# Weighted sums over visits: accumulated by tile in PSUM, one addition per group, weighing on GpSimd

## The chip, the cores and the metric

The kernel runs on one core of a Trainium2 chip. Times are device microseconds (us) of one execution. Its engines are TensorE (PE, with PEld for its weight loads), VectorE (DVE), ScalarE (ACT), GpSimd (POOL) and SyncE (SP), each with its own queue; a "q" behind the name (DVEq) is the engine's sequencer, which waits, computes addresses and issues.

## The reference

Four graph layers over 6250 nodes of 128 features and 100000 edges sorted by destination, each followed by a residual and a layer norm. The change touches the second one, an attention layer:

```
x_l, x_r = x @ Wl + bl, x @ Wr + br                    # 4 heads of 32 features
m     = leaky_relu(x_l[src] + x_r[dst] + e, 0.2)        # e: edge weight times We
alpha = einsum("ehc,hc->eh", m, att)
aexp  = exp(alpha - segment_max(alpha, dst)[dst])
out   = segment_sum(x_l[src] * aexp / segment_sum(aexp, dst)[dst], dst) + bias
```

Each node also has an edge to itself, whose weight is the largest weight of the edges that come to it.

## The kernel before, in words

Nodes lie in 49 tiles of 128 (TILES). The sorted edges lie in chunks of 128, and a pair of a chunk and a tile that it reaches is a visit: 832 of them (VISITS), about 17 to a tile, in 104 groups (GROUPS) of eight (U), run as 26 rounds (ROUNDS) of four (RING). `tiles_row` holds each visit's tile number, `relA` each edge's place in that tile.

The attention layer goes over all groups twice. The **first pass** (from L807, L1215, L536, L634) gathers x_l rows by GpSimd's indirect DMAs (L541) into a ring of four buffers `msg`, stores them to `gathered` (L445) and computes the scores into `ext`: 9 numbers a visit and edge, four weights, four maxima and the largest weight. Between the passes the maxima are found, the scores shifted, a sum buffer is zeroed (L1321) and ScalarE takes the exponentials (L642). The **second pass** is the stage that is changed:

- SyncE reads `gathered` back into the ring (`read_back`, L450 to L455), a buffer when the matmuls that used it are done (`s_mm`).
- VectorE (`sum_round`, L1344) goes over the groups. For a group it loads eight tile numbers into registers (`registers`, L1349, whose load is at L365), waits for the group's matmuls, and then, for each of the eight visits, adds that visit's 137 sums (128 features and 9 numbers, GW) from PSUM to its tile's place in `accG` in SBUF (L1358). Between these additions it prepares the group after the next, in quarters: `matrices` (L1329) builds one-hot matrices of edge to node, and `weigh` copies the nine numbers beside the features (L1335) and multiplies the features by their head's weight (L1336).
- TensorE (L838 to L845) takes eight matmuls a group, each one-hot matrix by its 137 columns (L844), each into a place of its own; two sets of eight places (`gsum`) are used in turn.

After the last addition VectorE divides, adds the self edge and normalizes (L1376 to L1405). ScalarE and GpSimd have no work in the stage. GpSimd's queue then goes on to `column_rows` (L544), gathers of the last layer; ScalarE's to a second exponential (L644); SyncE's to the strips of the third layer (L461).

The order on each engine is that of its program; engines meet by semaphores alone: `s_back` (a buffer is read back), `s_oh` (one-hot matrices built), `s_msgs` (weighed), `s_mm` (matmuls of a group done), `s_add` (additions done). Long before, SyncE copies the tile numbers into `tiles_row` (L416) and VectorE waits for that at L1163, before the first layer.

The core of the stage on VectorE, of the kernel before:

```python
for u, t in enumerate(tiles):
    dve.wait_ge(s_add, g8 + (U * (GROUPS + j) + u + ADD0))
    part = accG[:, bass.ds(t * GW, GW)]
    dve.tensor_tensor(part, part, gsum(j % 2, u), ALU.add).then_inc(s_add, 1)
```

Of the kernel before, what the change touches and what calls it, by code (L numbers as in the profile page):

```python
# [5 lines left out]
ALU = mybir.AluOpType  # L6
# [10 lines left out]
P = 128  # L17
U = 8
# [17 lines left out]
def build(nc, x, src, dst, edge_weight, W1, b1, W2, b2, W3, b3, gWl, gbl, gWr, gbr, gWe, gatt, gbias,  # L36
# [28 lines left out]
    with ctx:  # L65
        def sb(name, shape, dt=F32):
            return ctx.enter_context(nc.sbuf_tensor(name, shape, dt))
# [4 lines left out]
        def sem(name):  # L72
            return ctx.enter_context(nc.semaphore(name))
# [29 lines left out]
        GW = D + EXT  # L103
        EXT0 = -(-TILES * GW // 64) * 64
        QB = 2 * 7 * P
# [14 lines left out]
        wA = sb("wA", [P, VP])  # L120
        tiles_row = sb("tiles_row", [1, VP], I32)
        tvT = sb("tvT", [VT, P], I32)
# [75 lines left out]
        s_exp = sem("s_exp")  # L198
        s_msgs = sem("s_msgs")
        s_out = sem("s_out")  # L200
        block = ctx.enter_context(nc.Block())
# [48 lines left out]
        Y = big[:, TW:2 * TW].rearrange("p (t f) -> p t f", f=D)  # L250
        accG = big[:, 0:TILES * GW]
        ext = big[:, EXT0:EXT0 + VISITS * EXT].rearrange("p (v a) -> p v a", a=EXT)
        diag = work[:, 0:2 * U * P].rearrange("p (b u f) -> p b u f", b=2, f=P)
# [3 lines left out]

        def gsum(h, u):
            return banks[:, 4 * h + u // 3, (u % 3) * GW:(u % 3 + 1) * GW]

# [58 lines left out]
        def go(name):  # L319
            return GO.index(name) + 1  # L320
# [62 lines left out]
        def _(sp):  # L383
# [31 lines left out]
            for g in range(VT):  # L415
                sp.dma_start(tiles_row[0:1, g * P:(g + 1) * P], tvT[g:g + 1, :]).then_inc(s_tv, 16)  # L416

# [61 lines left out]
        def _(pool):  # L479
# [56 lines left out]
            with pool.Fori(0, ROUNDS) as i:  # L536
                for j in range(RING):
                    pool.wait_ge(s_staged, i * RING + (j + 1))
                    pool.sem_inc(s_pass, 1)
                    for u in range(U):  # L540
                        pool.indirect_dma_start(msg[:, j, u, :], None, tab[0][:, :],  # L541
                                                bass.IndirectOffsetOnAxis(ap=stage[:, j * U + u:j * U + u + 1].bitcast(U32), axis=0)).then_inc(s_gath[j], 16)

            def column_rows(r):  # L544
                pool.wait_ge(s_tab, stored(("x3", "h3")[r]))
                pool.wait_ge(s_pe, BATCH[f"unmap 4 {NB - 1}" if r == 0 else f"mean 0 {NB - 1}"] + 1)
                for t in range(CT):
                    pool.indirect_dma_start(V[:, t, :], None, tab[1 + r][:, :],  # L548
                                            bass.IndirectOffsetOnAxis(ap=nodei[:, t:t + 1].bitcast(U32), axis=0)).then_inc(s_xcol[t // BT], 16)
# [6 lines left out]
        def _(act):  # L556
# [84 lines left out]
            act.wait_ge(s_go, go("shifted"))  # L641
            act.activation(ext[:, :, 0:H], ext[:, :, 0:H], ACT.Exp).then_inc(s_exp, 1)  # L642
            act.wait_ge(s_go, go("self shifted"))
            act.activation(c12, c12, ACT.Exp).then_inc(s_exp, 1)  # L644
# [31 lines left out]
        def _(pe):  # L676
# [161 lines left out]
            with pe.Fori(0, ROUNDS) as i:  # L838
                for j in range(RING):
                    pe.wait_ge(s_oh, i * RING + (GROUPS + 1 + j + 1))  # L840
                    pe.wait_ge(s_add, i * (RING * U) + (U * (GROUPS + j) + ADD0 - U))
                    pe.wait_ge(s_msgs, i * RING + (j + 1))
                    for u in range(U):
                        last = pe.matmul(gsum(j % 2, u), oh[:, j % 2, u, :], rows_of[:, j, u, :], start=True, stop=True)  # L844
                    last.then_inc(s_mm, 1)  # L845
            pe.wait_ge(s_add, U * GROUPS * 2 + ADD0)

# [41 lines left out]
        def _(dve):  # L889
# [3 lines left out]
            def link(ins):  # L893
                n_chain[0] += 1
                ins.then_inc(s_chain, 1)
                dve.wait_ge(s_chain, n_chain[0])
# [16 lines left out]
            def over(a, n=TILES):  # L913
                return a.rearrange("p (o f) -> p o f", o=1).to_broadcast([P, n, a.shape[1]])
# [12 lines left out]

            dve.sem_inc(s_add, ADD0)
            dve.memset(work[:, 2048:2048 + NC // 2], 0.0).then_inc(s_none, 1)
            dve.wait_ge(s_const, CONSTS)  # L930
# [231 lines left out]
            dve.wait_ge(s_xin, 32)  # L1162
            dve.wait_ge(s_tv, 16 * VT)  # L1163
            dve.wait_ge(s_w, 16 * 23)
# [155 lines left out]
            link(dve.tensor_scalar(ext[:, :, 0:H], ext[:, :, 0:H], 0.0, None, ALU.min))  # L1320
            link(dve.memset(accG, 0.0))  # L1321
            reached("shifted")
# [4 lines left out]

            def matrices(first, n, j, u0):
                return dve.tensor_tensor(oh[:, j % 2, u0:u0 + n, :], over(iota_f[:, 0:P], n),  # L1329
                                         relA[:, first].rearrange("p (u o) -> p u o", o=1).to_broadcast([P, n, P]), ALU.is_equal)  # L1330

            def weigh(first, n, j, u0):
                m = msg[:, j, u0:u0 + n, :].rearrange("p u (h c) -> p u h c", h=H)
                w = ext[:, first, 0:H].rearrange("p u (h o) -> p u h o", o=1).to_broadcast([P, n, H, HC])
                dve.tensor_copy(rows_of[:, j, u0:u0 + n, D:GW], ext[:, first, :])  # L1335
                return dve.tensor_tensor(m, m, w, ALU.mult)  # L1336

            for j in range(2):
                dve.wait_ge(s_mm, GROUPS + RING)
                matrices(slice(j * U, (j + 1) * U), U, j, 0).then_inc(s_oh, 1)  # L1340
                dve.wait_ge(s_back[j], 16)
                weigh(slice(j * U, (j + 1) * U), U, j, 0).then_inc(s_msgs, 1)

            def sum_round(i, last):  # L1344

                g8 = i * (RING * U)
                for j in range(RING):
                    more = not (last and j >= RING - 2)
                    tiles = registers(mybir.EngineType.DVE, tiles_row, g8 + j * U, U, TILES - 1)  # L1349

                    dve.wait_ge(s_mm, i * RING + (GROUPS + j + 1 + RING))
                    if more:
                        dve.wait_ge(s_back[(j + 2) % RING], i * 16 + 16 + 16 * (j >= RING - 2))
                    for u, t in enumerate(tiles):

                        dve.wait_ge(s_add, g8 + (U * (GROUPS + j) + u + ADD0))
                        part = accG[:, bass.ds(t * GW, GW)]
                        dve.tensor_tensor(part, part, gsum(j % 2, u), ALU.add).then_inc(s_add, 1)  # L1358
                        if more:
                            u0 = u // 2 * 2  # L1360
                            first = bass.ds(g8 + ((j + 2) * U + u0), 2)
                            if u % 2 == 0:
                                made, s_made = matrices(first, 2, j, u0), s_oh
                            else:
                                made, s_made = weigh(first, 2, (j + 2) % RING, u0), s_msgs
                            if u >= U - 2:
                                made.then_inc(s_made, 1)

# [3 lines left out]
            dve.sem_inc(s_oh, 1)  # L1372
            dve.wait_ge(s_add, U * GROUPS * 2 + ADD0)

# [97 lines left out]
```

## Time and profile before

| | |
|---|---|
| time, median of 3 runs | 5916.75 us (5915.93 to 5918.79) |
| profiled execution: its time | 5908.38 us |
| profiled execution: its span, first to last instruction | 5906.6 us |
| mean granted TensorE clock | 0.774 |
| busy: PE, PEld, DVE | 3654.8, 3434.3, 3224.2 us |
| busy: POOL, ACT | 2743.5, 1466.5 us |
| largest group | L772, dense matmuls, 2099.6 us |
| one-hot matmuls of the second pass, L844 | 325.3 us |
| additions of the second pass, L1358 | 242.0 us |
| one-hot builds and multiplications, L1329 and L1336 | 172.9 and 173.2 us |

Busy times are of the whole span of one engine; engines work beside each other, so they don't add up to the span. A group's line gives line, engine and operation, what it writes and reads, the count, its busy time and the mean of one instruction in ns, and the engine's idle time just before, with what ended it. A timeline line gives start and length in us. The granted clock is a share of full speed: 1.00 and 0.50 are TensorE's two levels.

### The profile page before, as it was taken

The page shows a single profiled execution, that of the slowest core. Times are in us where ns is not written, and L with a number is a line of the kernel's source. Part 1 is how long each engine was busy: PE and PEld are TensorE (multiplying, and loading weights), DVE is VectorE, ACT ScalarE, POOL GpSimd, SP SyncE. Part 2 cuts the span into 40 slices and gives each one's busy share as a digit, 9 for nine tenths or more (in the row PEclk, how much of TensorE's full clock was granted, in tenths as well). Part 3 has the DMA queues.
Part 4 walks back from the last instruction along what each step waited for, and adds up shares of the span by engine and source line. Part 5 has one row for each costly group of instructions (what it writes and reads, how often), then busy time and mean ns, then how long its engine had stood idle before and what let it go on. Part 6 is the DMA issues. An engine that isn't in the chain of part 4 may idle for free.

```text
span 5906.6 us, 77122 instructions
## 1 busy us (share of the span) xinstructions
PE 3654.8 (62%) x25853; PEld 3434.3 (58%) x25854; DVE 3224.2 (55%) x5968; ACT 1466.5 (25%) x2147; POOL 2743.5 (46%) x2556
## 2 busy tenths in 40 slices
PE   0924000039999998455555551555539999889897
PEld 0623000039999998344444441455439979889797
DVE  8735000024444545577777777888874434544445
ACT  0000000025455454001101010000045435545455
POOL 0477777777787777777777770000000000030300
PEclk9955555569999999655555555777769999989998
DMA  9990000038588583233333331333228538578685
GB/s 379 412 371 1 0 0 0 0 114 266 187 254 267 169 270 119 74 94 98 98 95 98 95 97 35 92 117 103 79 96 266 184 110 266 188 257 268 226 267 167
DMA packets 550299, 927.58 MB, mean 157 GB/s; under 512 B 98579, under 2 KB 339817, under 8 KB 537366
## 3 DMA queue, kind: packets, MB, share of 16 engines
q1 hardware_dynamic: 454626, 698.30, 37.3%
q10 hardware_dynamic: 14260, 162.21, 6.7%
q0 software_dynamic: 81152, 63.62, 4.6%
q8 instruction: 160, 2.62, 0.2%
q14 instruction: 101, 0.83, 0.0%
HBM read 692.09 MB, written 231.77 MB: 156 GB/s over the span
## 4 chain that ended last, share of the span: by engine, by line
POOL 42%; PE 22%; issue 16%; DVE 12%; ACTq 3%; DVEq 2%; DMA 2%; ACT 1%; POOLq 0%; SPq 0%
PE banks L772 19%; POOL cells_b L533 15%; POOL cells L516 13%; POOL work L541 12%; ACTq L611 3%; DVE big L1358 3%; PE banks L707 2%; DVE work L1335 1%; DVE V L1118 1%; DVE work L1329 1%; DMA cells<-work 1%; DVE work L1336 1%; ACT X L566 1%; DVE Z L1141 1%; DVEq L365 1%
## 5 line engine op out<-in xcount | busy, mean ns | idle before, releaser
L772 PE MATMUL banks<-rows,wides 128*128 128x256 f32 x17150 | 2099.6, 285 | 839.1 <-ACT wides L591 767.7
L772 PEld LDWEIGHTS banks<-rows,wides 128*128 128x128 f32 x17150 | 2077.7, 193 | 860.7 <-issue 766.6
L1109 DVE CAST wides<-big 128x768 fp32r<-128x768 f16 (+1 forms) x1380 | 811.1, 592 | 1857.7 <-PE banks L772 1112.7
L591 ACT CAST wides<-big 128x768 fp32r<-128x768 f16 x1380 | 1147.9, 833 | 1673.0 <-PE banks L772 926.1
L533 POOL DMA_INDIRECT cells_b<-queue_i x784 | 907.4, 1157 | 241.0 <-issue 238.6
L548 POOL DMA_INDIRECT V<-tab,nodei x100 | 116.8, 1168 | 1929.5 <-DMA tab<-X 1622.5
L541 POOL DMA_INDIRECT work<-tab,stage x832 | 880.1, 1058 | 253.5 <-issue 251.1
L516 POOL DMA_INDIRECT cells<-big x784 | 796.8, 1016 | 298.9 <-issue 238.6
L811 PE MATMUL banks<-ident,work 128*128 128x128 f32 x832 | 193.3, 408 | 459.6 <-DVE work L1209 459.6
L844 PE MATMUL banks<-work 128*128 128x137 f32 x1664 | 325.3, 370 | 240.2 <-DVE work L1336 240.2
L817 PE MATMUL banks<-V,work 128*128 x1664 | 386.7, 426 | 133.4 <-ACT work L640 133.4
L817 PEld LDWEIGHTS banks<-V,work 128*128 128x128 f32 x1664 | 358.8, 327 | 173.0 <-issue 173.0
L844 PEld LDWEIGHTS banks<-work 128*128 128x128 f32 x1664 | 299.7, 266 | 266.0 <-DVE work L1336 266.0
L811 PEld LDWEIGHTS banks<-ident,work 128*128 128x128 f32 x832 | 153.4, 212 | 487.5 <-DVE work L1209 487.5
L640 ACT COPY work<-banks 128x1024 f32<-128x1024 f32 x104 | 105.3, 1012 | 1058.5 <-PE banks L811 1058.5
L1358 DVE TENSOR_TENSOR big<-big,banks 128x137 f32 x832 | 242.0, 291 | 60.8 <-issue 56.8
L1222 DVE TENSOR_TENSOR Z<-banks,work 128x1024 f32<-128x1024 f32 x104 | 127.3, 1225 | 232.9 <-DMA work<-tab,stage 232.9
L1329 DVE TENSOR_TENSOR work<-iota_f,relA 128x256 f32<-128x256 f32 (+1 forms) x410 | 172.9, 422 | 3.5 <-ACT big L642 3.5
L1336 DVE TENSOR_TENSOR work<-work,big 128x256 f32<-128x256 f32 (+1 forms) x410 | 173.2, 422 | 0.0
L726 PE MATMUL banks<-work 128*128 128x100 f16 x784 | 153.5, 367 | 1.8 <-DVE work L1036 1.8
L750 PE MATMUL banks<-work 128*128 128x50 f16 x784 | 90.4, 278 | 103.1 <-DVE work L1081 103.1
L1209 DVE TENSOR_TENSOR work<-iota_f,relA 128x1024 f32<-128x1024 f32 x105 | 128.5, 1225 | 41.8 <-DVE big L1232 41.6
(291 smaller groups left out, 3151.7 us busy)
## 6 DMA issues: line engine op xcount, KB each, us to landing
big<-cells SPq DMA_DIRECT2D x490, 416.0 KB, 4.0
big<-cells SPq DMA_DIRECT2D x490, 384.0 KB, 3.8
big<-cells_b SPq DMA_DIRECT2D x300, 384.0 KB, 3.8
cells_b<-work ACTq DMA_DIRECT2D x50, 1600.0 KB
cells<-work ACTq DMA_DIRECT2D x49, 1600.0 KB
gathered<-work SPq DMA_DIRECT2D x104, 512.0 KB, 3.6
work<-gathered SPq DMA_DIRECT2D x104, 512.0 KB, 4.2
big<-cells_b SPq DMA_DIRECT2D x100, 416.0 KB, 4.4
```

Of the source, the lines that this page charges most:

```text
L516: pool.indirect_dma_start(cells[:, :], bass.IndirectOffsetOnAxis(ap=cell_i[:, c:c + 1].bitcast(U32), axis=0), count16[:, c:c + 1], None).t ...
L533: pool.indirect_dma_start(cells_b[:, :], bass.IndirectOffsetOnAxis(ap=queue_i[:, b % 2, u:u + 1].bitcast(U32), axis=0), queue_i[:, b % 2, ...
L541: pool.indirect_dma_start(msg[:, j, u, :], None, tab[0][:, :], bass.IndirectOffsetOnAxis(ap=stage[:, j * U + u:j * U + u + 1].bitcast(U32) ...
L591: act.copy(wides[:, 2 * m % QUEUE, 0:SPLIT * P], halves[:, m % HALVES, 0:SPLIT * P]).then_inc(s_widea, 1)
L772: last = pe.matmul(banks[:, j % 8, i % 2 * 256:i % 2 * 256 + 256], wides[:, q % QUEUE, at * P:(at + 1) * P], rows2[:, s, :], start=(s == 0 ...
L811: last = pe.transpose(pm[:, j % 2, u * P:(u + 1) * P], oh[:, j % 2, u, :], ident[:, :])
L817: last = pe.matmul(ps[:, j % 2, u, :], diag[:, j % 2, u, :], Vf[:, bass.ds(t * P, P)], start=True, stop=True)
L844: last = pe.matmul(gsum(j % 2, u), oh[:, j % 2, u, :], rows_of[:, j, u, :], start=True, stop=True)
L1109: dve.tensor_copy(wides[:, (2 * m + 1) % QUEUE, 0:(tiles - SPLIT) * P], halves[:, m % HALVES, SPLIT * P:tiles * P]).then_inc(s_wided, 1)
L1329: return dve.tensor_tensor(oh[:, j % 2, u0:u0 + n, :], over(iota_f[:, 0:P], n), relA[:, first].rearrange("p (u o) -> p u o", o=1).to_broad ...
L1336: return dve.tensor_tensor(m, m, w, ALU.mult)
L1358: dve.tensor_tensor(part, part, gsum(j % 2, u), ALU.add).then_inc(s_add, 1)
```

## The change

The second pass is shared out anew. TensorE adds a visit's sums onto the place of its tile, counted from the tile of the group's first visit: nine places (ACROSS) of 137 columns, three to a bank, in two sets (`gslots`) used in turn. The places are read from a second row of numbers, `slots_row`, which SyncE fills with seven more DMAs and VectorE turns into column offsets ahead of the first layer. ScalarE writes zeros over the set that is to be used next, once its sums are added. VectorE keeps the one-hot builds, now one of 128x1024 a group, and adds the nine places in one instruction of 128x1233 to nine neighbouring tiles of the sum buffer, which gets eight tiles more. GpSimd copies the nine numbers and multiplies the features, in a loop of its own. Two semaphores are new: `s_sum` (a group's addition done) and `s_clear` (a set zeroed).

```diff
+        ACROSS = U + 1
+        tile_rows = sb("tile_rows", [64, VP], I32)
+        tiles_row, slots_row = tile_rows[0:1, :], tile_rows[32:33, :]
+        accP = big[:, 0:(TILES + ACROSS - 1) * GW]
-        def gsum(h, u):
-            return banks[:, 4 * h + u // 3, (u % 3) * GW:(u % 3 + 1) * GW]
+        gsums = [banks[:, 4 * h:4 * h + 3, :].rearrange("p b n -> p (b n)") for h in range(2)]
+        gslots = [banks[:, 4 * h:4 * h + 3, 0:3 * GW] for h in range(2)]
...
# SyncE
-                sp.dma_start(tiles_row[0:1, g * P:(g + 1) * P], tvT[g:g + 1, :]).then_inc(s_tv, 16)
+                for row in (tiles_row, slots_row):
+                    sp.dma_start(row[:, g * P:(g + 1) * P], tvT[g:g + 1, :]).then_inc(s_tv, 16)
...
# GpSimd, behind the first pass
+            pool.wait_ge(s_exp, 1)
+            with pool.Fori(0, ROUNDS) as i:
+                for j in range(RING):
+                    of_group = bass.ds(i * (RING * U) + j * U, U)
+                    m = msg[:, j, :, :].rearrange("p u (h c) -> p u h c", h=H)
+                    by_head = ext[:, of_group, 0:H].rearrange("p u (h o) -> p u h o", o=1).to_broadcast([P, U, H, HC])
+                    pool.wait_ge(s_back[j], i * 16 + 16)
+                    pool.tensor_copy(rows_of[:, j, :, D:GW], ext[:, of_group, :]).then_inc(s_msgs, 1)
+                    pool.tensor_tensor(m, m, by_head, ALU.mult).then_inc(s_msgs, 1)
...
# ScalarE, behind the exponentials
+            with act.Fori(0, ROUNDS) as i:
+                for j in range(RING):
+                    act.wait_ge(s_sum, i * RING + (j + 1))
+                    act.copy(gslots[j % 2], zeros[:, 0:1].rearrange("p (a b) -> p a b", b=1).to_broadcast([P, 3, 3 * GW])).then_inc(s_clear, 1)
...
# TensorE
+                    slots = registers(mybir.EngineType.PE, slots_row, i * (RING * U) + j * U, U, (U - 1) * GW + 2 * (512 - 3 * GW))
                     pe.wait_ge(s_oh, i * RING + (GROUPS + 1 + j + 1))
-                    pe.wait_ge(s_add, i * (RING * U) + (U * (GROUPS + j) + ADD0 - U))
-                    pe.wait_ge(s_msgs, i * RING + (j + 1))
-                    for u in range(U):
-                        last = pe.matmul(gsum(j % 2, u), oh[:, j % 2, u, :], rows_of[:, j, u, :], start=True, stop=True)
+                    pe.wait_ge(s_clear, i * RING + (j + 1))
+                    pe.wait_ge(s_msgs, i * (2 * RING) + (2 * j + 2))
+                    for u, slot in enumerate(slots):
+                        last = pe.matmul(gsums[j % 2][:, bass.ds(slot, GW)], oh[:, j % 2, u, :], rows_of[:, j, u, :], start=False, stop=False, skip_group_check=True)
                     last.then_inc(s_mm, 1)
...
# VectorE, ahead of the first layer
+            link(dve.tensor_copy(tile_no, slots_row))
+            link(dve.tensor_tensor(grouped(slot_no), grouped(tile_no), grouped(tile_no)[:, :, 0:1].to_broadcast([1, VP // U, U]), ALU.subtract))
+            link(dve.tensor_scalar(bank_of, slot_no, 2.5, None, ALU.is_gt))
+            link(dve.scalar_tensor_tensor(out=bank_of, in0=slot_no, scalar=5.5, in1=bank_of, op0=ALU.is_gt, op1=ALU.add))
+            link(dve.tensor_scalar(bank_of, bank_of, float(512 - 3 * GW), None, ALU.mult))
+            link(dve.scalar_tensor_tensor(out=slot_no, in0=slot_no, scalar=float(GW), in1=bank_of, op0=ALU.mult, op1=ALU.add))
+            link(dve.tensor_copy(slots_row, slot_no))
...
# VectorE, second pass
-            link(dve.memset(accG, 0.0))
+            link(dve.memset(accP, 0.0))
...
+            def matrices(first, j):
+                dve.tensor_tensor(oh[:, j % 2, :, :], over(iota_f[:, 0:P], U),
+                                  relA[:, first].rearrange("p (u o) -> p u o", o=1).to_broadcast([P, U, P]), ALU.is_equal).then_inc(s_oh, 1)
...
-                    tiles = registers(mybir.EngineType.DVE, tiles_row, g8 + j * U, U, TILES - 1)
+                    (t,) = registers(mybir.EngineType.DVE, tiles_row, g8 + j * U, 1, TILES - 1)
                     dve.wait_ge(s_mm, i * RING + (GROUPS + j + 1 + RING))
-                    for u, t in enumerate(tiles):
-                        dve.wait_ge(s_add, g8 + (U * (GROUPS + j) + u + ADD0))
-                        part = accG[:, bass.ds(t * GW, GW)]
-                        dve.tensor_tensor(part, part, gsum(j % 2, u), ALU.add).then_inc(s_add, 1)
...
+                    if not (last and j >= RING - 2):
+                        matrices(bass.ds(g8 + (j + 2) * U, U), j)
+                    dve.wait_ge(s_sum, i * RING + (j + 2))
+                    part = accP[:, bass.ds(t * GW, ACROSS * GW)].rearrange("p (b n) -> p b n", b=3)
+                    dve.tensor_tensor(part, part, gslots[j % 2], ALU.add).then_inc(s_sum, 1)
```

## Rows read from the trace of the kernel before

**Rows 1.** The page's chain that ended last, by engine, shares of the span

```profile
POOL 42%; PE 22%; issue 16%; DVE 12%; ACTq 3%; DVEq 2%; DMA 2%; ACT 1%; POOLq 0%; SPq 0%
```

**Rows 2.** Timeline of VectorE, begin, one turn and end of the stage

```profile
3719.57 1.23 DVE L1329 TENSOR_TENSOR work<-iota_f,relA 128x1024 f32<-128x1024 f32 x1 [3.54 <-ACT big L642]
...
3906.69 0.30 DVE L1358 TENSOR_TENSOR big<-big,banks 128x137 f32 x1 [0.47 <-issue]
...
4274.23 6.69 DVE L1381 TENSOR_TENSOR big<-big,brow 128x6272 f32<-128x6272 f32 x1
```

**Rows 3.** Busy time by stretch: PE, PEld, DVE, ACT, POOL, clock, DMA

```profile
3727.00:4274.00 547.00, 320.55 (x1640) 294.94 (x1638) 487.43 (x2054) 0.00 (x0) 0.00 (x0) 0.76 0.35 102
```

**Rows 4.** Groups by line and form, 3714 to 4275 us

```profile
L844 PE MATMUL banks<-work 128*128 128x137 f32 x1664 | 325.3, 370 | 240.2 <-DVE work L1336 240.2
...
L1358 DVE TENSOR_TENSOR big<-big,banks 128x137 f32 x832 | 242.0, 291 | 60.8 <-issue 56.8 <-PE banks L844 1.2 <-DVE big L1358 0.5
L1336 DVE TENSOR_TENSOR work<-work,big 128x256 f32<-128x256 f32 x408 | 170.8, 419 | 0.0
L1329 DVE TENSOR_TENSOR work<-iota_f,relA 128x256 f32<-128x256 f32 x408 | 170.5, 418 | 0.0
L1335 DVE COPY work<-big 128x18 f32 x400 | 67.3, 168 | 0.0
...
L1321 DVE MEMSET big<- 128x6713 f32 x1 | 5.7, 5653 | 1.5 <-issue 1.5
```

**Rows 5.** Timeline of the first pass, 3003 to 3009 us

```profile
3003.37 1.23 DVE L1209 TENSOR_TENSOR work<-iota_f,relA 128x1024 f32<-128x1024 f32 x1 [0.66 <-DVE big L1232]
3003.80 1.61 POOL L541 DMA_INDIRECT work<-tab,stage  x1 [0.30 <-issue]
...
3005.07 1.22 DVE L1222 TENSOR_TENSOR Z<-banks,work 128x1024 f32<-128x1024 f32 x1 [0.48 <-DMA work<-tab,stage]
...
3005.72 0.94 POOL L541 DMA_INDIRECT work<-tab,stage  x1 [0.30 <-issue]
...
3006.66 1.01 ACT L640 COPY work<-banks 128x1024 f32<-128x1024 f32 x1 [10.81 <-PE banks L811]
...
3007.90 2.29 PE L817 MATMUL banks<-V,work 128*128 x9 [1.28 <-ACT work L640]
```

**Rows 6.** Groups by line: VectorE with an operand in PSUM, ScalarE's copies

```profile
L1222 DVE TENSOR_TENSOR Z<-banks,work 128x1024 f32<-128x1024 f32 x104 | 127.3, 1225 | 232.9 <-DMA work<-tab,stage 232.9
...
L640 ACT COPY work<-banks 128x1024 f32<-128x1024 f32 x104 | 105.3, 1012 | 1058.5 <-PE banks L811 1058.5
...
L575 ACT COPY V<-banks 128x896 f32<-128x896 f32 x42 | 38.1, 906 | 173.5 <-PE banks L707 91.1 <-PE banks L694 82.4
```

**Rows 7.** PE's timeline, two groups; stretches within each (clock before the last two)

```profile
3901.07 4.02 PE L844 MATMUL banks<-work 128*128 128x137 f32 x16 [2.27 <-DVE work L1336]
...
3911.49 2.14 PE L844 MATMUL banks<-work 128*128 128x137 f32 x16 [1.36 <-DVE work L1336]
...
3902.00:3903.00 1.00, 1.00 (x6) 1.00 (x6) 1.00 (x6) 0.00 (x0) 0.00 (x0) 0.50 0.50 149
...
3912.00:3913.00 1.00, 1.00 (x11) 1.00 (x10) 1.00 (x5) 0.00 (x0) 0.00 (x0) 1.00 0.84 238
```

**Rows 8.** Lines 365 and 1163 (ns, starts in us); VectorE's wait thereafter

```profile
L365 PEldq TENSOR_LOAD <-tiles_row x104: 587/592/785, 2385.9 to 3549.0; - x104
...
L1163 DVEq EVENT_SEMAPHORE  x1: 21/21/21, 516.3 to 516.3; - x1
...
DVE wides L1109 <- DMA big<-cells: 742.0, 3, 740.4
```

**Rows 9.** Groups by line of GpSimd

```profile
L500 POOL CAST identr<-ident 128x128 fp32r<-128x128 f32 x1 | 0.3, 291 | 0.1
...
L488 POOL MEMSET zeros<- 128x128 f32 x1 | 0.2, 242 | 0.0
...
L489 POOL MEMSET epsb<- 128x1 f32 x1 | 0.1, 137 | 0.0
```

More of the change, by code:

```diff
@@ L103, in build @@
         GW = D + EXT
-        EXT0 = -(-TILES * GW // 64) * 64
+        ACROSS = U + 1
+        EXT0 = -(-(TILES + ACROSS - 1) * GW // 64) * 64
         QB = 2 * 7 * P
@@ L120, in build @@
         wA = sb("wA", [P, VP])
-        tiles_row = sb("tiles_row", [1, VP], I32)
+        tile_rows = sb("tile_rows", [64, VP], I32)
+        tiles_row, slots_row = tile_rows[0:1, :], tile_rows[32:33, :]
         tvT = sb("tvT", [VT, P], I32)
@@ L199, in build @@
         s_msgs = sem("s_msgs")
+        s_sum = sem("s_sum")
+        s_clear = sem("s_clear")
         s_out = sem("s_out")
@@ L839, in _ @@
                 for j in range(RING):
+                    slots = registers(mybir.EngineType.PE, slots_row, i * (RING * U) + j * U, U, (U - 1) * GW + 2 * (512 - 3 * GW))
                     pe.wait_ge(s_oh, i * RING + (GROUPS + 1 + j + 1))
-                    pe.wait_ge(s_add, i * (RING * U) + (U * (GROUPS + j) + ADD0 - U))
-                    pe.wait_ge(s_msgs, i * RING + (j + 1))
-                    for u in range(U):
-                        last = pe.matmul(gsum(j % 2, u), oh[:, j % 2, u, :], rows_of[:, j, u, :], start=True, stop=True)
+                    pe.wait_ge(s_clear, i * RING + (j + 1))
+                    pe.wait_ge(s_msgs, i * (2 * RING) + (2 * j + 2))
+                    for u, slot in enumerate(slots):
+                        last = pe.matmul(gsums[j % 2][:, bass.ds(slot, GW)], oh[:, j % 2, u, :], rows_of[:, j, u, :], start=False, stop=False, skip_group_check=True)
                     last.then_inc(s_mm, 1)
-            pe.wait_ge(s_add, U * GROUPS * 2 + ADD0)
+            pe.wait_ge(s_sum, GROUPS + 2)
             turns("turn X", lambda t: X[:, t, :], "x2")
@@ L928, in _ @@
             dve.sem_inc(s_add, ADD0)
+            dve.sem_inc(s_sum, 2)
             dve.memset(work[:, 2048:2048 + NC // 2], 0.0).then_inc(s_none, 1)
@@ L1162, in _ @@
             dve.wait_ge(s_xin, 32)
-            dve.wait_ge(s_tv, 16 * VT)
+            dve.wait_ge(s_tv, 32 * VT)
+            tile_no, slot_no, bank_of = [Zf[32:33, k * VP:(k + 1) * VP] for k in range(3)]
+            grouped = lambda a: a.rearrange("p (g u) -> p g u", u=U)
+            link(dve.tensor_copy(tile_no, slots_row))
[5 more added lines that the diff above has]
+            link(dve.tensor_copy(slots_row, slot_no))
             dve.wait_ge(s_w, 16 * 23)
@@ L1326, in _ @@
             dve.wait_ge(s_oh, GROUPS + 1)
[L1328 to L1336, printed above, removed]
+            def matrices(first, j):
+                dve.tensor_tensor(oh[:, j % 2, :, :], over(iota_f[:, 0:P], U),
+                                  relA[:, first].rearrange("p (u o) -> p u o", o=1).to_broadcast([P, U, P]), ALU.is_equal).then_inc(s_oh, 1)
             for j in range(2):
                 dve.wait_ge(s_mm, GROUPS + RING)
-                matrices(slice(j * U, (j + 1) * U), U, j, 0).then_inc(s_oh, 1)
-                dve.wait_ge(s_back[j], 16)
-                weigh(slice(j * U, (j + 1) * U), U, j, 0).then_inc(s_msgs, 1)
+                matrices(slice(j * U, (j + 1) * U), j)
             def sum_round(i, last):
@@ L1347, in sum_round @@
                 for j in range(RING):
-                    more = not (last and j >= RING - 2)
-                    tiles = registers(mybir.EngineType.DVE, tiles_row, g8 + j * U, U, TILES - 1)
+                    (t,) = registers(mybir.EngineType.DVE, tiles_row, g8 + j * U, 1, TILES - 1)
                     dve.wait_ge(s_mm, i * RING + (GROUPS + j + 1 + RING))
-                    if more:
-                        dve.wait_ge(s_back[(j + 2) % RING], i * 16 + 16 + 16 * (j >= RING - 2))
-                    for u, t in enumerate(tiles):
-                        dve.wait_ge(s_add, g8 + (U * (GROUPS + j) + u + ADD0))
-                        part = accG[:, bass.ds(t * GW, GW)]
-                        dve.tensor_tensor(part, part, gsum(j % 2, u), ALU.add).then_inc(s_add, 1)
[L1359 to L1367, printed above, removed]
+                    if not (last and j >= RING - 2):
[3 more added lines that the diff above has]
+                    dve.tensor_tensor(part, part, gslots[j % 2], ALU.add).then_inc(s_sum, 1)
             with dve.Fori(0, ROUNDS - 1) as i:
@@ L1372, in _ @@
             dve.sem_inc(s_oh, 1)
-            dve.wait_ge(s_add, U * GROUPS * 2 + ADD0)
+            dve.wait_ge(s_sum, GROUPS + 2)
             aG = accG.rearrange("p (t a) -> p t a", a=GW)
```

## The prediction

> **What bounds the kernel now.** The page comes first. Its chain [rows 1] gives GpSimd and its DMA issues 42% and TensorE 22%; VectorE is 12%: over the whole span it is no bound. But stages have bounds of their own, and the change touches one, the weighted sums, so I read it by itself. It runs from the first one-hot matrices, started at 3719.57, to the end of the last addition, where the next line starts at 4274.23 [rows 2]: 554.7 us for 104 groups, 5.27 us a group in the loop. In 547 us of it VectorE is busy 487, TensorE 321, ScalarE and GpSimd nothing at all [rows 3]. Split by form [rows 4], a group on VectorE is 8 additions of 291 ns (2.33 us), 4 one-hot builds of 418 (1.67), 4 copies of 168 (0.67) and 4 multiplications of 419 (1.68), 6.35 us by the sum of the rows; neighbours overlap at their ends, and the turn is 5.27, of which 0.47 is an idle gap, marked issue, while eight tile numbers are loaded into registers [rows 2]. TensorE waits 240 us for VectorE's multiplications; VectorE waits for TensorE once, for 1.2 us [rows 4]. So the stage is bound by VectorE, and what is taken off VectorE is gained until another chain is longer. The rest of the kernel follows the stage in a straight line (the next VectorE line starts as the last addition ends) and moves with it.
>
> **What replaces it, per group.** Four engines share the work.
>
> VectorE keeps one one-hot build of 128x1024, 1.23 us by the same operation in the first pass [rows 5], and one addition of 128x1233 with one operand in PSUM. For that the row is L1222, 1225 ns for 1024 columns, and L1358, 291 for 137 [rows 4, 6]: 1.05 ns a column, so 1.44 us. Its register load shrinks from eight values to one and can run while the 1.44 us addition works: nothing. Without that cover it is under the 0.47 us seen now, and the port below has more slack than that. VectorE alone would need 2.7 us.
>
> ScalarE zeroes 128x1233 of PSUM. Its copies take 1012 ns for 1024 columns and 906 for 896 [rows 6], 0.83 ns a column: 1.19 us. Those rows read PSUM and write SBUF; a copy the other way isn't in the trace. Below I allow 0.3 us less, above twice the price; taken as the row.
>
> TensorE does the same eight matmuls, into places read from registers. A group took 4.02 us while the granted clock was 0.50 and 2.14 where it was 1.00 [rows 7], its two levels being 1.2 and 2.4 GHz. Adding onto what lies in PSUM instead of starting anew I price at nothing: bounds are zero and the price of one more matmul a group, 0.25. The eight slot numbers cost a load of 0.59 us and some register arithmetic on TensorE's sequencer [rows 8], which runs ahead while earlier matmuls work; uncovered it would add 0.6 us to the chain below, which still stays under the port.
>
> GpSimd is the unknown. It copies 128x72 and multiplies 128x1024 by a broadcast, two inputs. The trace has only small operations [rows 9]: a memset of 128x1 takes 137 ns, of 128x128 242, a cast of 128x128, one read and one write, 291. So a written stream costs 0.83 ns a column and a copying pair 1.2. The copy is 0.14 + 72 x 1.2 = 0.22 us. For the multiplication: if the second input is free, 0.14 + 1024 x 1.2 = 1.37 us; if it is one more stream at 0.83, 0.14 + 1024 x 2.03 = 2.2; if each input costs a cast's pair, 2.6; if the write comes on top of that, 3.45. I take 2.2, since a second input has to be fetched and 0.83 is the one stream price seen, and keep 1.4 and 3.45 for the range. The Trainium skill (GPSIMD Engine Reference, Elementwise — side-by-side cycle accounting) measures 4497 ns for a two-input addition of 2048 columns and advises VectorE for this; half of it would be 2.25 and the sum below would rise by 5 us.
>
> **Do GpSimd and VectorE get in each other's way?** In the first pass they ran together, and the rows tell [rows 5]. GpSimd's instruction at 3003.80 starts in the middle of the one-hot build at 3003.37, whose inputs both lie in SBUF; it takes 1.61 us and ends 0.81 after the build. The next, at 3005.72, starts in the middle of L1222, one of whose inputs is in PSUM, and takes 0.94. So a one-hot build holds GpSimd up to its end, an addition out of PSUM doesn't. The Trainium skill (SBUF — State Buffer, Who interferes with whom) has it as a rule: a VectorE instruction with two SBUF inputs and a GpSimd one that reads SBUF share a read interface, and the later waits out the earlier, in either order. These rows agree for one order; the other order isn't shown there.
>
> Taken as such a turn, build, copy and multiplication follow one another: 1.22 + 0.22 + 2.2, and 0.1 for each of two hand-overs (the idle time before L500, rows 9): **3.84 us a group**.
>
> The other limit is a loop over two groups, as there are two sets of PSUM places and of one-hot matrices: matmuls end, build 1.22, addition 1.44, zeroing 1.19, matmuls 2.14, with hand-overs of 0.1, 0.05 and 0.23 (VectorE to TensorE 3004.60 to 3004.65, ScalarE to TensorE 3007.67 to 3007.90, rows 5): 6.3 us for two, **3.15 us a group** at the full clock. At the half clock it is 8.2, 4.1 a group. I take the full clock: in this stage TensorE rose to it although it had idled 1.4 us before [rows 7], and at the half clock a turn of 3.84 would leave it no idle time at all. So the port decides, at 3.84.
>
> **The sum**, against the profiled execution (span 5906.6, time 5908.38). Group loop 104 x 3.84 = 399.4. After the last matmuls' inputs come matmuls and the last addition, 2.14 + 1.44 and hand-overs, 4.0. The memset grows from 6713 to 7809 columns at 5653/6713 ns [rows 4]: 0.9. Together 404.3 for 554.7: 150.4 us less, 5758 for this execution. It was 8.4 us under the median of the runs shown, 5916.75; from that I forecast **5766**.
>
> **Moved or added elsewhere, at nothing.** Seven more DMAs on SP bring the tile numbers to a second row, and seven chained VectorE operations on 896 columns (1.1 us each by L1222) turn them into places, some 8 us. VectorE reaches that point at 516 us and afterwards waits 740 us for the scattered matrix [rows 8]; without that cover 8 us. SP's next work, the strips, stands behind the same scatter. GpSimd's new loop is queued between the first pass and a gather much later, ScalarE's between two exponentials; both engines do nothing in this stage now [rows 3]. Behind GpSimd's wait for a read-back stands only its next group. The read-backs keep their release, a group's matmuls, and four buffers: the first reader of one idles 0.0 us now [rows 4]; at 3.84 a group the four last 15.4 us instead of 21. If they came late, GpSimd would be the one to wait.
>
> **Rivals.** (1) The port is no obstacle, or the multiplication costs under 1.5 us. Then the two-group loop decides: 3.2 a group, 333 + 4.9, a gain of 217: 5700. For it: GpSimd's delays in the first pass were short. Chance 0.2. (2) TensorE stays at the half clock, as it was for half of this stage (0.76 in the mean, rows 3): 4.1 a group, 5793; where each build also waits out most of a multiplication, 4.8, 5866. Against: see above. 0.12. (3) The multiplication costs 2.6 to 3.45: 4.25 to 5.1 a group, 5808 to 5896. 0.08. (4) Slower: GpSimd's multiplication by a broadcast over rows 137 apart falls out of any price seen. Now a group is 5.27 us, so from (554.7 - 4.9)/104 = 5.29, a multiplication of 3.65 us, GpSimd makes it slower; at 5.1 us, two casts for each input, the turn is 6.7, 702 us, and the kernel 6064. Everything else would then wait for GpSimd. The skill's price above speaks against it. 0.05. The forecast's own case, turns of 3.5 to 4.2, holds 0.55: 5730 to 5805.
>
> **How the numbers follow.** The range takes in the forecast's case, rival 1 and the nearer half of rivals 2 and 3: 5695 to 5830; some 0.17 lies outside. About 0.2% is what a measurement can tell from no change; between 5905 and 5929 only the far end of rival 3 and the near end of rival 4 fall: 0.01. Slower 0.05, faster 0.94.
>
> **What would show it.** Right: GpSimd busy some 2.5 us in each group and the engine with the least idle time; one-hot builds whose starts stand at ends of GpSimd's instructions, or GpSimd's starts at their ends; VectorE waiting for TensorE, or held before the build; clock near 1.00 over the stage; turns of 3.8. Wrong: a GpSimd row far from 2.2, builds and multiplications that overlap freely (rival 1), clock 0.50 and TensorE without gaps (rival 2), or time that appears outside the stage.

## The result, and the profile after

The changed kernel takes **5710.36 us** (median of 8 runs, 5702.19 to 5720.73), the kernel before in the same runs 5917.14: a ratio of 0.9654 [0.9643, 0.9665]. The forecast was 5766; the time lies inside its range of 5695 to 5830, nearer to rival 1's 5700 than to the forecast. The profiled execution has a span of 5705.1 us, 201.5 less than before, and the stage, from the first one-hot matrices to the line behind the last addition, went from 554.7 to 351.7 us (3717.60 to 4069.28 below): 203.0 less. So the whole gain lies in the stage.

First the page's chain that ended last, by engine; it answers to [rows 1].

```profile
POOL 43%; PE 25%; issue 15%; DVE 8%; ACTq 3%; DMA 2%; ACT 2%; DVEq 1%; POOLq 0%; SPq 0%
```

VectorE's share fell from 12% to 8%. Next a stretch of the stage, with the columns of [rows 3].

```profile
3740.00:3860.00 120.00, 80.40 (x605) 73.03 (x604) 100.11 (x76) 43.99 (x37) 82.59 (x76) 1.00 0.56 163
```

The clock is 1.00 where it was 0.76; over the whole stage it is 0.97. GpSimd (82.6 of 120) is not the engine with the least idle time, as the forecast had it; VectorE still is (100.1). The groups by line and form of the stage, 3714 to 4080 us, to be laid beside [rows 4]:

```profile
L865 PE MATMUL banks<-work 128*128 128x137 f32 x1664 | 228.5, 291 | 138.8 <-ACT banks L662 103.8 <-POOL work L558 27.9 <-POOL work L557 7.0
...
L558 POOL TENSOR_TENSOR work<-work,big 128x1024 f32<-128x1024 f32 x104 | 200.6, 1929 | 0.0
L1377 DVE TENSOR_TENSOR big<-big,banks 128x1233 f32 x104 | 148.5, 1428 | 2.3 <-PE banks L865 2.3
L1360 DVE TENSOR_TENSOR work<-iota_f,relA 128x1024 f32<-128x1024 f32 x104 | 139.0, 1337 | 73.9 <-PE banks L865 70.3 <-ACT big L658 3.5
L662 ACT COPY banks<-zeros 128x1233 f32<-128x1233 f32 x104 | 123.6, 1189 | 224.2 <-DVE big L1377 224.2
L557 POOL COPY work<-big 128x72 f32 x104 | 34.3, 329 | 275.3 <-DMA work<-gathered 275.3
...
L1352 DVE MEMSET big<- 128x7809 f32 x1 | 6.6, 6566 | 1.7 <-issue 1.7
```

Addition, zeroing and memset cost what rows of before had said (1.44, 1.19 and 6.58 us forecast). GpSimd's multiplication takes 1.93, not 2.2. And the idle time tells who waits: TensorE for ScalarE's zeroing (103.8 us), the build for TensorE (70.3), ScalarE for VectorE's addition. These three name each other: a loop. GpSimd waits for the read-backs, 275.3 us in this line; 162.3 of them are one wait ahead of its first copy, 113.1 lie within the stage. So it is not what decides. Nor are the read-backs: in experiment 3 below the same ones keep up with 2.64 us a group. The timeline, begin, two turns (a turn is the time from one addition's start to the next) and end:

```profile
3717.60 2.36 DVE L1360 TENSOR_TENSOR work<-iota_f,relA 128x1024 f32<-128x1024 f32 x2 [3.54 <-ACT big L658]
...
3804.13 2.14 PE L865 MATMUL banks<-work 128*128 128x137 f32 x16 [1.09 <-ACT banks L662]
3804.33 1.43 DVE L1377 TENSOR_TENSOR big<-big,banks 128x1233 f32 x1
3804.50 0.25 POOL L557 COPY work<-big 128x72 f32 x1 [1.19 <-DMA work<-gathered]
3804.70 1.92 POOL L558 TENSOR_TENSOR work<-work,big 128x1024 f32<-128x1024 f32 x1
3805.80 1.19 ACT L662 COPY banks<-zeros 128x1233 f32<-128x1233 f32 x1 [1.91 <-DVE big L1377]
3806.42 1.29 DVE L1360 TENSOR_TENSOR work<-iota_f,relA 128x1024 f32<-128x1024 f32 x1 [0.66 <-PE banks L865]
...
3807.63 1.43 DVE L1377 TENSOR_TENSOR big<-big,banks 128x1233 f32 x1
...
3809.09 1.19 ACT L662 COPY banks<-zeros 128x1233 f32<-128x1233 f32 x1 [2.10 <-DVE big L1377]
...
3810.51 2.14 PE L865 MATMUL banks<-work 128*128 128x137 f32 x16 [1.16 <-ACT banks L662]
3810.69 1.43 DVE L1377 TENSOR_TENSOR big<-big,banks 128x1233 f32 x1
...
3899.80 1.92 POOL L558 TENSOR_TENSOR work<-work,big 128x1024 f32<-128x1024 f32 x1
3899.84 2.96 DVE L1360 TENSOR_TENSOR work<-iota_f,relA 128x1024 f32<-128x1024 f32 x1 [7.64 <-PE banks L865]
...
4069.28 6.69 DVE L1391 TENSOR_TENSOR big<-big,brow 128x6272 f32<-128x6272 f32 x1
```

Follow one set of places: matmuls 3804.13 to 3806.27, build 3806.42 to 3807.71, addition from 3807.63, zeroing 3809.09 to 3810.28, matmuls at 3810.51: 6.38 us for two groups. That is the two-group loop, forecast at 6.3; the additions come 3.30 and 3.06 us after each other. The forecast held that the port, at 3.84 a group, would hide this loop.

The port is there all the same. The build at 3899.84 starts 0.04 us after a multiplication and takes 2.96 us instead of 1.22: it ends 1.08 us after the multiplication's end at 3901.72. Builds are 1337 ns in the mean, 112 over the 1225 of L1222, of the same size and with one operand in PSUM [rows 6].

One loss was not foreseen at all. Over the 104 additions the turn is 3.19 us, except for seven turns in the middle that take 34.6 us together, where seven of 3.19 would be 22.3: 12.3 us lost. The waits from 3860 to 3960 us (total, times, longest), a line of SyncE's queue, and a stretch with the columns of [rows 3]:

```profile
POOL work L557 <- DMA work<-gathered: 38.2, 23, 10.2
...
3877.65 0.73 SPq L464 DMA_DIRECT2D Z<-tab  x1
...
3880.00:3920.00 40.00, 23.70 (x144) 22.50 (x144) 25.21 (x18) 10.29 (x9) 20.00 (x19) 0.83 0.63 194
```

GpSimd waits 10.2 us for one read-back. SyncE's queue at 3877.65 has L464, the copy of a whole 3.2 MB table into `Z`, between the read-backs. The turn that waits takes 11.96 us, 8.8 over 3.19. The other 3.5 us fall to the six turns behind it: TensorE had idled 6.2 us, its granted clock is 0.83 in this stretch, and three times two groups of matmuls take 5.7 to 5.9 us instead of 4.28.

### The profile page after: what moved, and what is told of

Same layout as the page of the kernel before. It is cut to its first block, busy times and chain, and to the rows that moved or that the text cites. A ratio compares the mean times of both kernels' runs of the same rounds, so it can differ in the third digit from the quotient of the medians.

```text
span 5705.1 us, 74745 instructions
## 1 busy us (share of the span) xinstructions
PE 3559.2 (62%) x25853; PEld 3344.8 (59%) x25854; DVE 3018.0 (53%) x4121; ACT 1590.2 (28%) x2251; POOL 2969.7 (52%) x2764
## 4 chain that ended last, share of the span: by engine, by line
POOL 43%; PE 25%; issue 15%; DVE 8%; ACTq 3%; DMA 2%; ACT 2%; DVEq 1%; POOLq 0%; SPq 0%
PE banks L792 20%; POOL cells_b L539 16%; POOL cells L522 14%; POOL work L547 13%; ACTq L627 3%; PE banks L865 2%; PE banks L727 2%; DVE big L1377 1%; ACT banks L662 1%; DVE V L1140 1%; DMA cells<-work 1%; DVE Z L1163 1%; ACT X L582 1%; PE banks L714 0%; DMA work<-gathered 0%
## 5 line engine op out<-in xcount | busy, mean ns | idle before, releaser
L865 PE MATMUL banks<-work 128*128 128x137 f32 x1664 | 228.5, 291 | 138.8 <-ACT banks L662 103.8
L865 PEld LDWEIGHTS banks<-work 128*128 128x128 f32 x1664 | 208.6, 195 | 158.9 <-issue 158.9
L1253 DVE TENSOR_TENSOR Z<-banks,work 128x1024 f32<-128x1024 f32 x104 | 127.4, 1225 | 225.0 <-DMA work<-tab,stage 225.0
L558 POOL TENSOR_TENSOR work<-work,big 128x1024 f32<-128x1024 f32 x104 | 200.6, 1929 | 0.0
L662 ACT COPY banks<-zeros 128x1233 f32<-128x1233 f32 x104 | 123.6, 1189 | 224.2 <-DVE big L1377 224.2
L1360 DVE TENSOR_TENSOR work<-iota_f,relA 128x1024 f32<-128x1024 f32 x104 | 139.0, 1337 | 73.9 <-PE banks L865 70.3
L557 POOL COPY work<-big 128x72 f32 x104 | 34.3, 329 | 275.3 <-DMA work<-gathered 275.3
```

Of the source, the lines that this page charges most:

```text
L558: pool.tensor_tensor(m, m, by_head, ALU.mult).then_inc(s_msgs, 1)
L662: act.copy(gslots[j % 2], zeros[:, 0:1].rearrange("p (a b) -> p a b", b=1).to_broadcast([P, 3, 3 * GW])).then_inc(s_clear, 1)
L865: last = pe.matmul(gsums[j % 2][:, bass.ds(slot, GW)], oh[:, j % 2, u, :], rows_of[:, j, u, :], start=False, stop=False, skip_group_check= ...
```

## The experiments

The theory, A: two limits stand side by side at nearly the same height. The two-group loop, 3.2 a group, decides; right below it lies the port, at a turn far under 3.84; under both lies VectorE itself. The main rival: the loop is only what the port's delays make of it, and the port decides. A third question is where the 12 us went, a fourth which part of the change earns what. Ratios are to the kernel before.

**1. The port taken away.** Two-input VectorE instructions with one operand in PSUM did not hold GpSimd [rows 5]. So the numbers that a build compares with go to a bank of PSUM that the stage leaves free:

```diff
+            link(dve.tensor_copy(banks[:, 3, 0:P], iota_f[:, 0:P]))
...
-                dve.tensor_tensor(oh[:, j % 2, :, :], over(iota_f[:, 0:P], U),
+                dve.tensor_tensor(oh[:, j % 2, :, :], over(banks[:, 3, 0:P], U),
```

> The one-hot build reads its row of numbers from PSUM, so it has one SBUF input. Theory A: builds no longer meet GpSimd, each takes 1.23 instead of 1.34 in the mean, GpSimd's copies 0.25 instead of 0.33; the loop stays: 3.15 a group, some 6 us less, 5704. Theory C (port alone): 2.65 a group, 5652. If the two inputs in SBUF had nothing to do with it, builds stay at 1.34 and the time at 5710.

5695.56 us, 0.9638 [0.9622, 0.9655]. From the groups by form:

```profile
L1362 DVE TENSOR_TENSOR work<-banks,relA 128x1024 f32<-128x1024 f32 x104 | 127.2, 1224 | 71.6 <-PE banks L865 70.1
...
L557 POOL COPY work<-big 128x72 f32 x104 | 25.6, 247 | 274.4 <-DMA work<-gathered 274.4
```

Every build now takes 1.22 and every copy 0.25: the delays are gone, so two operands in SBUF were their cause. But VectorE waits for TensorE as long as before (70.1 us), and without the seven turns of the stall the turn is 3.13 us where it was 3.19. By the ratios alone the gain is not certain, as the intervals overlap; in the traces, first to last addition takes 330.0 us instead of 340.5. The port cost little here; the loop decides. The rival falls.

**2. The loop taken away.** VectorE adds a group's sums before it builds the next matrices, so that the build is no longer between matmuls and zeroing:

```diff
-                    if not (last and j >= RING - 2):
-                        matrices(bass.ds(g8 + (j + 2) * U, U), j)
                     dve.wait_ge(s_sum, i * RING + (j + 2))
...
                     dve.tensor_tensor(part, part, gslots[j % 2], ALU.add).then_inc(s_sum, 1)
+                    if not (last and j >= RING - 2):
+                        matrices(bass.ds(g8 + (j + 2) * U, U), j)
```

> VectorE adds a group's sums before it builds the next matrices, so that zeroing and build lie beside each other: the loop falls from 6.3 to 5.2 for two groups, 2.6 a group. Theory A: the port's turn remains, 3.1 to 3.3 a group: no more than 10 us less, 5700 to 5715. Theory B (loop alone): VectorE's 2.8, 5667.

5684.91 us, 0.9619 [0.9603, 0.9635], more than expected: without the loop the median turn is 3.06. Its timeline:

```profile
3811.28 1.92 POOL L558 TENSOR_TENSOR work<-work,big 128x1024 f32<-128x1024 f32 x1
...
3812.50 1.79 DVE L1360 TENSOR_TENSOR work<-iota_f,relA 128x1024 f32<-128x1024 f32 x1
...
3813.15 1.24 POOL L557 COPY work<-big 128x72 f32 x1
...
3814.35 1.92 POOL L558 TENSOR_TENSOR work<-work,big 128x1024 f32<-128x1024 f32 x1
```

Here the port decides, and its turn can be read: multiplication 1.92 (to 3813.20), then the build until 3814.29, 1.09 more, then the copy, which started while the build was held and ends 0.10 after it; next multiplication at 3814.35. 1.92 + 1.09 + 0.06 = **3.07**, where the forecast had 1.22 + 0.22 + 2.2 + 0.2 = 3.84.

**3. Both taken away**, the two edits together.

> Both edits. Theory A: neither limit is left, VectorE's 2.8 a group, 5667, while each edit alone gives less than 10 us. Theory B: 5667, and so would the order alone. Theory C: 5667, and so would the numbers in PSUM alone.

5648.41 us, 0.9554 [0.9538, 0.957]. From the changed kernel's 0.9654 the edits alone took 0.0016 and 0.0035, both together take 0.0100, about twice their sum. The traces say it more sharply: from first to last addition the edits alone take 10.6 and 19.6 us of 340.5, both together 59.0. Each limit had hidden the other. That is theory A. What is left is VectorE:

```profile
3811.97 1.44 DVE L1377 TENSOR_TENSOR big<-big,banks 128x1233 f32 x1
...
3813.32 1.22 DVE L1362 TENSOR_TENSOR work<-banks,relA 128x1024 f32<-128x1024 f32 x1
...
3814.55 1.44 DVE L1377 TENSOR_TENSOR big<-big,banks 128x1233 f32 x1
```

A build starts as an addition ends and the other way round; the median turn is 2.64.

**4. Less on GpSimd.** The edit of experiment 2, and GpSimd multiplies the first two heads only; the other two are left without weights.

```diff
-                    m = msg[:, j, :, :].rearrange("p u (h c) -> p u h c", h=H)
-                    by_head = ext[:, of_group, 0:H].rearrange("p u (h o) -> p u h o", o=1).to_broadcast([P, U, H, HC])
+                    m = msg[:, j, :, 0:D // 2].rearrange("p u (h c) -> p u h c", h=H // 2)
+                    by_head = ext[:, of_group, 0:H // 2].rearrange("p u (h o) -> p u h o", o=1).to_broadcast([P, U, H // 2, HC])
```

> GpSimd weighs two of the four heads (heads 2 and 3 stay unweighed) and VectorE adds before it builds. Theory A (two limits lie side by side in the changed kernel at 3.2 us a group: the two-group loop of build, addition, zeroing and matmuls, 6.3 us for two, and the port's turn of build, copy and multiplication, 1.23 + 2.06): both limits are cut, to 2.6 and 2.4, so VectorE's own work decides, 1.23 + 1.43 + 0.15 = 2.8 a group: 43 us under the changed kernel, about 5667. Theory B (the loop alone is a limit): the same 2.8, 5667. Theory C (the port alone is one): the same. It shows whether the floor is VectorE, and is the measure for the next three.

5647.13 us, 0.9559 [0.9543, 0.9575], a median turn of 2.64: the same as experiment 3, by another way. A multiplication of 512 columns takes 1057 ns, and the builds 1219: the port then has room, and VectorE decides again, lower than the 2.8 expected.

**5. More on GpSimd**, a second multiplication of 512 columns into a spare place, with the port and without it:

```diff
+                    spare = work[:, j * 512:(j + 1) * 512].rearrange("p (u h c) -> p u h c", u=U, h=H // 2)
+                    pool.tensor_tensor(spare, V[:, 0:U, 0:D // 2].rearrange("p u (h c) -> p u h c", h=H // 2), by_head[:, :, 0:H // 2, :], ALU.mult)
                     pool.tensor_tensor(m, m, by_head, ALU.mult).then_inc(s_msgs, 1)
```

> GpSimd multiplies 512 columns more in each group, of other data into a spare place, some 1.0 us. With a port used in turns: 1.23 + 2.06 + 1.0 less the 0.2 by which the last turn showed it shorter, 4.1 a group, 90 us over the changed kernel. Without one the loop hides it: 3.2, no change.

5796.48 us in one run, turns of 4.08. With the edit of experiment 1 as well:

> The same, with the row of numbers for the builds in PSUM. With the port out of the way the 3.06 us of GpSimd fit beside VectorE: 3.15 a group by the loop, within 10 us of the kernel with the numbers in PSUM alone. If builds and multiplications hinder each other in another way than by their SBUF inputs, 4.1 as without this edit.

5707.27 us in one run. The builds of the two, first with the numbers in SBUF, then in PSUM:

```profile
L1362 DVE TENSOR_TENSOR work<-iota_f,relA 128x1024 f32<-128x1024 f32 x104 | 229.5, 2208 | 67.3 <-PE banks L867 63.7 <-ACT big L660 3.5
```

```profile
L1364 DVE TENSOR_TENSOR work<-banks,relA 128x1024 f32<-128x1024 f32 x104 | 127.3, 1224 | 72.4 <-PE banks L867 71.5
```

The same extra work costs 86 us over the changed kernel through the port (turns of 4.08 instead of 3.2). Without the port it costs next to nothing: the mean turn is 3.21, stall included, where experiment 1 has 3.20. Its GpSimd just fits beside the loop, as the last column before the clock shows:

```profile
3740.00:3860.00 120.00, 81.35 (x608) 73.80 (x608) 97.25 (x77) 45.32 (x39) 118.99 (x116) 1.00 0.58 166
```

GpSimd is busy 119.0 of 120 us, but TensorE's waits there name ScalarE (33.0 us) and VectorE (6.3), not GpSimd. It is the port that made it a bound.

**6. Is the price of 2.2 wrong, or the case?** The weights' place is taken by columns that lie side by side, so the products are not the reference's.

```diff
-                    by_head = ext[:, of_group, 0:H].rearrange("p u (h o) -> p u h o", o=1).to_broadcast([P, U, H, HC])
+                    by_head = V[:, 0:U, :].rearrange("p u (h c) -> p u h c", h=H)
```

> The multiplication on GpSimd takes its second input from 1024 separate columns (of another buffer: the weights are not the reference's) in place of four broadcast numbers a visit. If a second input costs a stream of its own whatever it is, as the prediction's 2.2 us had it, the row stays at 1.92 us; if the broadcast is what makes it 1.92, the row rises to 2.2 or more, and the kernel by some 0.15 us a group or more, 15 us.

```profile
L558 POOL TENSOR_TENSOR work<-work,V 128x1024 f32<-128x1024 f32 x104 | 226.6, 2179 | 0.0
```

The run took 5718.19 us; the row is the group by form. With a second input of its own 1024 columns the instruction takes 2179 ns; with one whose every number is read 32 times, 1929. Why a repeated number is cheaper is not shown.

**7. The middle stall.** The large copy goes in seven parts, each behind a seventh of the read-backs:

```diff
-            read_back(0, ROUNDS // 2)
-            sp.dma_start(Z[:, :, :], tab[0].rearrange("(t p) f -> p t f", p=P)).then_inc(s_xlback, 16)
-            read_back(ROUNDS // 2, ROUNDS)
+            for n in range(NB):
+                read_back(n * ROUNDS // NB, (n + 1) * ROUNDS // NB)
+                sp.dma_start(Z[:, n * BT:(n + 1) * BT, :], tab[0][n * BT * P:(n + 1) * BT * P, :].rearrange("(t p) f -> p t f", p=P)).then_inc(s_xlback, 16)
...
-            dve.wait_ge(s_xlback, 32)
+            dve.wait_ge(s_xlback, 16 + 16 * NB)
```

> The copy of 3.2 MB that stands in the middle of the read-backs on SyncE's queue is issued in seven parts, one after every three or four rounds. The read-backs then wait for a seventh of it at a time, which the four buffers cover: the turns of 12.0, 5.1 and 6.2 us in the middle vanish, 10 to 13 us less than the changed kernel, ratio 0.9635. If these turns came from something else, they stay: 0.9654.

5700.9 us, 0.9641 [0.9628, 0.9655]: by the time alone inconclusive, the interval overlaps that of the changed kernel. The trace decides; the wait that answers to the one shown above:

```profile
POOL work L557 <- DMA work<-gathered: 31.5, 31, 1.5
```

The longest wait in the middle is 1.5 us instead of 10.2, and the seven turns there take 22.5 us instead of 34.6: the copy was the cause, and nearly all of the 12.3 us come back at this place. First to last addition gains less, 332.0 us instead of 340.5, since in this execution the first seven turns took 25.6 us instead of 22.7. The granted clock was 0.81 from 3728 to 3770 us there, 0.93 from 3720 to 3760 in the changed kernel's.

**8. Which part earned what.** First without GpSimd: its loop goes, and VectorE copies and multiplies behind the addition.

```diff
+            def weigh(first, j):
+                m = msg[:, j, :, :].rearrange("p u (h c) -> p u h c", h=H)
+                w = ext[:, first, 0:H].rearrange("p u (h o) -> p u h o", o=1).to_broadcast([P, U, H, HC])
+                dve.tensor_copy(rows_of[:, j, :, D:GW], ext[:, first, :]).then_inc(s_msgs, 1)
+                dve.tensor_tensor(m, m, w, ALU.mult).then_inc(s_msgs, 1)
...
+                        weigh(bass.ds(g8 + (j + 2) * U, U), (j + 2) % RING)
```

> The changed kernel with copy and multiplication back on VectorE, GpSimd without work: summing by tile and zeroing alone. VectorE needs 1.23 + 1.43 + 0.2 + 1.22 and hand-overs, 3.9 to 4.0 a group, longer than the loop: some 75 us over the changed kernel, ratio to the kernel before 0.978. If the loop or something outside VectorE held the changed kernel, it stays near 0.965.

5757.88 us, 0.973 [0.9712, 0.9748], turns of 3.72. So the change without GpSimd's part earns 159 of the 207 us. That part holds more than the sums in PSUM with one addition a group: build, copy and multiplication also come once a group instead of four times, and one tile number is loaded instead of eight. What each of these earns is not shown. Then the reverse, the sums of before and GpSimd's loop, with VectorE's copies and multiplications gone:

```diff
-            def weigh(first, n, j, u0):
...
-                            if u % 2 == 0:
-                                made, s_made = matrices(first, 2, j, u0), s_oh
-                            else:
-                                made, s_made = weigh(first, 2, (j + 2) % RING, u0), s_msgs
+                            if u % 2 == 0:
+                                made = matrices(first, 2, j, u0)
```

> The kernel before with copy and multiplication on GpSimd, eight additions and four builds a group left on VectorE: the weighing alone. Without a shared port VectorE would need 8 x 0.21 + 4 x 0.34 + 0.47, 3.5 a group, ratio 0.969. With it, one build in each group waits for a multiplication and the copies wait for builds: 3.6 to 4.6, ratio 0.971 to 0.988.

5941.69 us, **1.0039** [1.003, 1.0049]: a miss, slower than before although over a third of VectorE's work by the rows (2.35 of 6.35 us, [rows 4]) is gone. From the groups by form, then from the timeline:

```profile
L1339 DVE TENSOR_TENSOR work<-iota_f,relA 128x256 f32<-128x256 f32 x408 | 303.3, 743 | 0.0
```

```profile
3900.64 1.92 POOL L552 TENSOR_TENSOR work<-work,big 128x1024 f32<-128x1024 f32 x1
3900.78 2.06 DVE L1339 TENSOR_TENSOR work<-iota_f,relA 128x256 f32<-128x256 f32 x1
```

A quarter build of 0.42 us [rows 4] that meets a multiplication takes 2.06, and each group has four of them; in the mean they take 743 ns. To see that this is the reason, the edit of experiment 1 on top:

> The weighing alone on GpSimd, with eight additions a group, and the row of numbers for the builds in PSUM. If the builds' waits for the multiplication made that weighing slower than the kernel before (749 ns a build in place of 418, 5.59 us a group in place of 5.27, where a group without such a wait took 4.38), the turns fall to about 4.4 and the ratio to the kernel before to 0.984 or 0.985. If eight additions and their waits for one another make it slow by themselves, it stays near 1.004.

5818.1 us, 0.9865 [0.9848, 0.9881], the builds back at their old time, the mean turn 4.48 us instead of 5.59:

```profile
L1341 DVE TENSOR_TENSOR work<-banks,relA 128x256 f32<-128x256 f32 x408 | 170.6, 418 | 0.0
```

So the port alone turned a gain of 1.4% into a loss of 0.4%. In the change a build is delayed by only 0.11 us in the mean, and GpSimd's part gains: 0.973 without it, 0.9654 with it.

**9. All three mends**, experiments 1, 2 and 7 together.

> Addition first, the numbers in PSUM and the split copy together. VectorE's 2.64 us a group in every group, no stall in the middle: 9 to 10 us under the kernel with the first two, ratio 0.954.

**5636.58 us**, 0.9535 [0.9522, 0.9548], faster than both kernels. Group by form and busy time of a stretch:

```profile
L1362 DVE TENSOR_TENSOR work<-banks,relA 128x1024 f32<-128x1024 f32 x104 | 126.5, 1217 | 0.0
```

```profile
3740.00:3960.00 220.00, 178.06 (x1331) 161.34 (x1330) 212.33 (x168) 99.20 (x84) 176.21 (x168) 1.00 0.73 211
```

VectorE is busy 212.3 of 220 us, across the place where the stall was; first to last addition takes 271.9 us, 281.6 in experiment 3, which kept the copy whole.

## Why the prediction was right, and where it was not

- **What bound the stage before.** Right: VectorE. The change took work off it and gained, and experiment 9 ends at VectorE again. But what is taken off it is not always gained: in experiment 8 the weighing alone, moved to GpSimd, made the kernel 0.4% slower, since the builds left on VectorE became longer.
- **The terms from rows.** Right: addition 1.43 (1.44 forecast), zeroing 1.19 (1.19), matmuls 2.14 at clock 1.00, memset 6.57 (6.58), two-group loop 6.38 (6.3). The clock was taken as full; it is 1.00 in the first stretch shown, 0.97 over the stage, 0.83 behind the stall.
- **The slots at nothing.** Right: the seven operations run at 517 to 523 us, and VectorE's longest wait for the scattered matrix is then still 734.8 us, where it was 740.4 [rows 8].
- **The port.** Its rule was right in both orders: the build at 3899.84 waits out a multiplication, and in experiment 2 the copy waits out the build. The Trainium skill (SBUF — State Buffer, Who interferes with whom) says so of two SBUF operands; experiment 1 agrees, one operand in PSUM and builds of 1.22.
- **The step that failed: "So the port decides, at 3.84."** The port's rule was right, the size of its turn not, and so it did not decide. Multiplication 1.92 for 2.2; hand-overs nothing for 0.2; copy 0.06 for 0.22; build 1.09 after the multiplication's end for 1.22: 3.07, shown where the port does decide (experiment 2). At that size it lies under the loop's 3.13 (experiment 1, without the stall) to 3.19, which the forecast had worked out, at 3.15, and set aside. The forecast's own case, turns of 3.5 to 4.2 and 5730 to 5805 us, did not come. The range holds the time because it had been widened to take in rival 1, at a chance of 0.2. The time came out at rival 1's, but not by its condition: the port is an obstacle, and the multiplication costs over 1.5. So that the time lies in the range is partly luck.
- **The price of the multiplication.** It was built from a second stream of full length. Experiment 6 gives 2179 ns for that, as forecast. This kernel's second input is a broadcast, and that costs 1.93. The estimate of 2.25 from the Trainium skill (GPSIMD Engine Reference, Elementwise — side-by-side cycle accounting) agrees with experiment 6 and not with the kernel.
- **Missing from the sum: the read-backs.** They were priced at nothing because four buffers would last 15.4 us. With turns of 3.2 they last 13, and the large copy between them held one back for 10.2 us. What the granted clock lost behind that wait was not in the sum either. The forecast looked at where read-backs wait, not at what else stands in SyncE's queue.
- **How it adds up.** The stage was forecast at 403.4, as 0.9 of the 404.3 is the memset ahead of it, and took 351.7, 51.7 less. The turns give 104 x (3.84 - 3.19) = 68, the stall takes 12 back, and the other 4 went to the first and last groups.
- **The sign.** Slower, by rival 4, needed a multiplication of 3.65 us; it costs 1.93.

## What to carry to other kernels

Two limits whose forecasts differ by a fifth are one question: the lower one may decide, and mending either alone gains little until both are mended. Before work goes to GpSimd beside VectorE, look at which VectorE instructions have two operands in SBUF, and at how long they are beside GpSimd's: moving one small, repeated operand to a free place in PSUM can be the whole remedy. When a stage becomes faster, reread every queue that feeds it for large transfers that the old pace had hidden.

## What the runs showed of the hardware

- A VectorE build held by a multiplication on GpSimd ends 1.08 to 1.09 us after the end of GpSimd's row, less than the 1.22 that it takes alone. Whether part of its work lies before that end, or GpSimd's row runs on past its last read, is not shown.
- GpSimd's instructions follow each other without a gap, and overlap: a copy's row of 0.25 us and the multiplication behind it start 0.20 apart (3804.50 and 3804.70).
- A multiplication of 1024 columns by 1024 columns takes GpSimd 2179 ns, by numbers that are each read 32 times 1929.
